# A four-layer graph network on one core: attention applied to h before the weights, and two layer-norm means moved to VectorE

### Which function is being tuned?

```python
h = jnp.maximum(_layernorm(x, axis=-1), 0.0)
x = x + _L0_gnn_ref(h, adj, ...)          # hypergraph convolutions, hidden width 512
h = jnp.maximum(_layernorm(x, axis=-1), 0.0)
x = x + _L1_gnn_ref(h, adj, W, a)
h = jnp.maximum(_layernorm(x, axis=-1), 0.0)
x = x + _L2_gnn_ref(h, adj, ...)          # K = 3 steps of attention diffusion
h = jnp.maximum(_layernorm(x, axis=-1), 0.0)
x = x + _L3_gnn_ref(h, adj, ...)

def _L1_gnn_ref(hidden_state, adjacent_matrix, W, a):
    Wh = jnp.einsum('bsi,io->bso', hidden_state, W)
    Wh1 = Wh @ a[:OUT_F, :]
    Wh2 = Wh @ a[OUT_F:, :]
    e = jax.nn.leaky_relu(Wh1 + jnp.swapaxes(Wh2, 1, 2), negative_slope=0.2)
    attention = jnp.where(adjacent_matrix > 0.5, e, NEG_INF)
    attention = jax.nn.softmax(attention, axis=1)
    return jax.nn.elu(jnp.einsum('bst,bto->bso', attention, Wh))
```

### What was edited?

h of the second layer is multiplied by the attention first, from the side that gives the product transposed, and then by W, in the next round's first steps. The two dots with a become products with W a (spread over all partitions once, `va`), which VectorE takes from a copy of h that ScalarE writes to PSUM. The logits stay in PSUM; the slope part of the leaky relu is made by ScalarE and the maximum of both by VectorE. For the third and fourth layer norm VectorE subtracts the means; the relu there was and is applied at the copy of the transposed h. Bank assignments, the orders of the steps, some transfers and the weight preparation of the opening change as well. The diff, cut to its core:

```diff
-        q = sb("q", G, C)
+        prod = sb("prod", 2, D)
-        wh = sb("wh", G, D)
+        h1r = sb("h1r", G, D)
+        va = sb("va", 2 * D)
+        wh12r = sb("wh12r", G, 2)
...
# TensorE: transposes of h, h @ W and attention, before
-                transposes(S["h1_ready"], r.front, "h1", S["h1T_ready"], b)
-                split_product(bank("wh", g)[:, 0:D + 2], lambda a, c: h1Ts[a][:, g, c, :],
-                              lambda b, c: wl1s[b][:, c, :], KC,
-                              0, (S["h1T_lo"], r.front(2 * (g // 2) + 2))).then_inc(S["wh_ready"], 1)
...
-                product(bank_pair("att", g), lambda c: pT[:, g, :],
-                        lambda c: wh[:, g, :], 1).then_inc(S["att_ready"], 1)
...
+            def front_mix(r, b):
+                if b == 1:
+                    wait(pe, S["vqk_copied"], r.late(3))
+                for g in (2 * b, 2 * b + 1):
+                    pe.wait_ge(S["h1_ready"], r.front(g + 1))
+                    pe.wait_ge(S["pT_scaled"], r.front(g + 1))
+                    for c in range(KC):
+                        at = ((g % 2) * KC + c) * P
+                        last = product(bank("yA", b)[:, at:at + P], lambda k: h1r[:, g, c * P:(c + 1) * P],
+                                       lambda k: pT[:, g, :], 1)
+                    last.then_inc(S["h1T_ready"], 1)
...
+                split_product(bank_pair("att", g), lambda a, c: h1Ts[a][:, g, c, :], lambda b, c: wl1s[b][:, c, :], KC,
+                              0, (S["h1T_lo"], r.front(2 * (g // 2) + 2))).then_inc(S["att_ready"], 1)
...
# ScalarE
-            def keep_wh(r, g):
-                act.wait_ge(S["wh12_ready"], r.front(G))
-                scaled(wh[:, g, :], bank("wh", g)[:, 0:D], rs[:, 1, g:g + 1]).then_inc(S["wh_kept"], 1)
+            def leaky_part(r, b):
+                act.wait_ge(S["q_ready"], r.front(2 * b + 2))
+                scaled(pT[:, 2 * b:2 * b + 2, :], logits(b), SLOPE).then_inc(S["qs_ready"], 2)
...
-                centre(2, x2, h, b, r.mid, S["nm2_ready"], S["h2_ready"])
-                centre(3, x3n, h, b, r.late, S["nm3_ready"], S["h3_ready"])
+                centre(1, x1, bank("hp", b).rearrange("p (g d) -> p g d", g=2), b, r.front, S["nm1_ready"], S["hp_ready"], 2 * b)
...
# VectorE
-                dve.scalar_tensor_tensor(pT[:, s, :], q[:, s, :], SLOPE, q[:, s, :], ALU.mult,
-                                         ALU.max).then_inc(S["lz"], 2)
+                dve.wait_ge(S["qs_ready"], r.front(2 * b + 2))
+                dve.tensor_tensor(pT[:, 2 * b:2 * b + 2, :], logits(b), pT[:, 2 * b:2 * b + 2, :],
+                                  ALU.max).then_inc(S["lz"], 2)
...
+            def front_dots(r, b):
+                dve.wait_ge(S["hp_ready"], r.front(2 * b + 2))
+                for g in (2 * b, 2 * b + 1):
+                    for k, done in enumerate((S["dot_a"], S["dots_ready"])):
+                        if g > 0:
+                            dve.wait_ge(done, r.front(g))
+                        dve.tensor_tensor_reduce(prod[:, k, :], va[:, k * D:(k + 1) * D],
+                                                 bank("hp", b)[:, (g % 2) * D:(g % 2 + 1) * D], 1.0, 0.0, ALU.mult,
+                                                 ALU.add, wh12r[:, g, k:k + 1]).then_inc(done, 1)
...
-                dve.reciprocal(rz[:, s], zsum[:, s]).then_inc(S["rz_ready"], 2)
+                dve.reciprocal(rz[:, s], zsum[:, s]).then_inc(S["rz_a"], 2)
+                dve.wait_ge(S["rz_a"], r.front(2 * b + 2))
+                dve.tensor_tensor(rz[:, s], rz[:, s], rs[:, 1, s], ALU.mult).then_inc(S["rz_ready"], 2)
...
-                spread_about(2, x2, b, r.mid, S["st2"], S["ag2"], S["nm2_ready"])
+                centred(2, x2, h, b, r.mid, S["st2"], S["ag2"], S["h2_ready"])
...
-                spread_about(3, x3n, b, r.late, S["st3"], S["ag3"], S["nm3_ready"])
+                centred(3, x3n, h, b, r.late, S["st3"], S["ag3"], S["h3_ready"])
# centred, unchanged and now called:
                 for g in gs:
                     dve.wait_ge(ag, value(g + 1))
                     dve.tensor_scalar(dst[:, g, :], src[:, g, :], mv[:, layer, g, 0:1], None, ALU.subtract, ALU.add,
                                       accum_out=unread[:, layer, g:g + 1]).then_inc(done, 1)
...
# TensorE's order: the product with W leads the next round, the mixing ends this one
                 if r.has_front:
                     front_w1(r, 0)
+                if past.has_front:
+                    front_att(past, 0)
+                    front_att(past, 1)
+                if past.has_mid:
+                    mid_az(past, 2)
+                    mid_az(past, 3)
+                if past.has_front:
+                    front_att(past, 2)
+                    front_att(past, 3)
...
+                if r.has_mid:
+                    mid_az(r, 0)
+                if r.has_front:
+                    front_mix(r, 0)
+                if r.has_mid:
+                    mid_az(r, 1)
+                if r.has_front:
+                    front_mix(r, 1)
```

More of the change, by code:

```diff
@@ L74, in gnn_stack @@
     PAIRS = G // 2
-    FIRST_STEADY = 5
-    LAST_SHIFT = 3
+    FIRST_STEADY = 6
+    LAST_SHIFT = 4
     ATT = wqkT.shape[1] // 2
@@ L223, in gnn_stack @@
         S = {n: sem(n) for n in names}
[L225 to L228, removed]
+        BANK = {"u": (1, 2, 0, 3), "y": (1, 4), "s": (3, 4), "d": (2,), "c2": (5, 0), "b1": (0, 3), "att": (3, 5),
[3 rows of a table added]
         def bank(name, k=0):
@@ L293, in load_x @@
                 wait(sp, S["h0_ready"], r.front(G))
-                if not r.steady and r.i in (0, 1, 2, 3,):
-                    wait(sp, S["xb_ready"], r.front(G))
+                wait(sp, S["xb_ready"], r.front(G))
                 sp.dma_start(x_in[:], group(x, r.i + 1)).then_inc(S["x_loaded"], 16)
@@ L303, in hand_adj @@
                 wait(sp, S["ak_ready"], r.late(G))
+                if not r.steady and r.i in (GROUPS - 2, GROUPS - 1, GROUPS,):
+                    wait(sp, S["al_ready"], r.mid(G))
                 sp.dma_start(adj_l[:], adj_m[:]).then_inc(S["adj_l_loaded"], 16)
@@ L382, in first_rows, with third_rows, bias_rows @@
                 pe.wait_ge(S["deg_ready"], G)
-                spread_rows(ps[:, 5, :], raw_rows[:, 0:2 * D]).then_inc(S["a_spread"], 1)
+                spread_rows(ps[:, 6, :], raw_rows[:, 0:2 * D]).then_inc(S["a_spread"], 1)
+            def third_rows(r):
+                pe.wait_ge(S["dotted"], 2 * KC)
+                for k in range(2):
+                    for c in range(KC):
+                        last = spread(ps[:, 1, (k * KC + c) * P:(k * KC + c + 1) * P], att_cols[:, c, k:k + 1])
+                last.then_inc(S["va_spread"], 1)
             def second_rows(r):
-                pe.wait_ge(S["yT_lo"], r.front(G))
-                pe.wait_ge(S["w2_centred"], HC)
+                pe.wait_ge(S["x1_ready"], r.front(G))
                 spread_rows(ps[:, 7, :], raw_rows[:, 2 * D:4 * D]).then_inc(S["aw_spread"], 1)
-                spread_rows(ps[:, 6, 0:D], raw_bk).then_inc(S["aw_spread"], 1)
-                spread_rows(ps[:, 6, D:2 * D], raw_bv).then_inc(S["aw_spread"], 1)
+            def bias_rows(r):
+                pe.wait_ge(S["hT_hi"], r.front(2))
+                spread_rows(ps[:, 4, 0:D], raw_bk).then_inc(S["aw_spread"], 1)
+                spread_rows(ps[:, 4, D:2 * D], raw_bv).then_inc(S["aw_spread"], 1)
             def next_s(r, b):
                 if b == 0:
-                    wait(pe, S["p10_copied"], r.mid(G))
+                    wait(pe, S["z_ready"], r.front(G))
                 elif b == 1:
-                    if not r.steady and r.i == 0:
-                        wait(pe, S["x1_ready"], r.front(2))
+                    wait(pe, S["zb_ready"], r.mid(G))
                 for g in (2 * b, 2 * b + 1):
@@ L427, in front_w1 @@
                     pe.wait_ge(S["w1_ready"], 1)
[L428 to L434, removed]
+                if hc == 0:
+                    wait(pe, S["yT_lo"], r.front(2))
                 pe.wait_ge(S["yT_copied"], r.front(G))
@@ L478, in mid_p10 @@
                     pe.wait_ge(S["weights_lo"], 4)
-                    pe.wait_ge(S["cols_ready"], 5)
-                if g == 1:
-                    wait(pe, S["p2_copied"], r.mid(2))
+                    pe.wait_ge(S["cols_ready"], 4)
+                if g == 0:
+                    wait(pe, S["p2_copied"], r.mid(3))
+                elif g == 1:
+                    wait(pe, S["p2_copied"], r.mid(G))
                 elif g == 2:
-                    wait(pe, S["zb_ready"], r.mid(G))
+                    wait(pe, S["x1_ready"], r.front(2))
+                    if not r.steady and r.i == GROUPS:
+                        wait(pe, S["h3T_lo"], r.late(2))
                 elif g == 3:
-                    wait(pe, S["p10_copied"], r.mid(3))
+                    wait(pe, S["x1_ready"], r.front(G))
```

(163 more changed lines are left out.)

412 lines of the change are left out of this document (136 added, 276 removed), and 3 rows, old and new, of the table BANK.

### What did one profiled run look like?

How to read it: one execution, slowest core, us unless ns; L and a number is a source line. 1 busy time by engine, 2 the same in 40 slices (tenths; PEclk the granted TensorE clock), 3 DMA queues, 4 the chain that set the end, 5 groups by cost and what they waited for, 6 DMA issues and landing times.

```text
span 1476.2 us, 32698 instructions
## 1 busy us (share of the span) xinstructions
PE 1409.3 (95%) x8920; PEld 1268.5 (86%) x8920; DVE 1155.9 (78%) x4237; ACT 1125.7 (76%) x2538; POOL 963.6 (65%) x974
## 2 busy tenths in 40 slices
PE   7799999999999999999999999999999999999985
PEld 5688989888988888988988988988898988898875
DVE  5777787888787888787888787888788788878663
ACT  4467877877877887778887788887787787787765
POOL 4556666766766766766766766676766676766634
PEclk9799999999999999999999999999999999999998
DMA  3010011111011111111111101111101111101001
GB/s 122 22 37 22 23 51 51 49 36 45 27 44 50 50 36 43 37 34 50 50 43 36 50 21 50 50 43 36 50 21 50 50 44 34 50 23 48 29 29 50
DMA packets 75374, 62.06 MB, mean 42 GB/s; under 512 B 3013, under 2 KB 70985, under 8 KB 75338
## 3 DMA queue, kind: packets, MB, share of 16 engines
q1 hardware_dynamic: 75338, 61.63, 13.3%
HBM read 36.45 MB, written 16.78 MB: 36 GB/s over the span
## 4 chain that ended last, share of the span: by engine, by line
PE 82%; DVE 8%; issue 7%; ACT 1%; DMA 0%; DVEq 0%; POOL 0%; POOLq 0%; ACTq 0%; SPq 0%
PE ps L352 36%; PE ps L337 20%; PE ps L356 18%; PE ps L459 6%; DVE q L1503 2%; PE ps L405 2%; DVE p L1495 1%; DVE qmax L1515 1%; DVE pT L1531 1%; DVE yT_lo L1248 1%; DVE pT L1509 1%; DVE stats L1339 0%; DVE rz L1526 0%; PE ps L619 0%; DMA x_in<-in_x 0%
## 5 line engine op out<-in xcount | busy, mean ns | idle before, releaser
L782 ACT ACTIVATE p<-ps,rs 128x512 f32<-128x512 f32 (+1 forms) x256 | 148.1, 592 | 122.4 <-PE ps L356 93.9
L1126 POOL TENSOR_TENSOR x3n<-p,x 128x512 f32<-128x512 f32 x64 | 82.1, 1282 | 195.3 <-ACT p L859 144.3
L1066 POOL TENSOR_TENSOR rs<-var_e,neg_half 128x4 f32<-128x4 f32 x160 | 165.2, 1032 | 25.6 <-POOL var_e L1064 5.8
L1086 POOL TENSOR_TENSOR hT_lo<-hT,hT_hi 128x512 fp32r<-128x512 f32 x126 | 161.8, 1303 | 22.1 <-ACT hT_hi L801 22.1
L352 PE MATMUL ps<-wl_hi,h2T_hi 128*128 128x258 f32 (+1 forms) x512 | 149.0, 372 | 1.2 <-DVE h2T_lo L1252 0.8
L891 ACT ACTIVATE h<-x,nmean 128x256 f32<-128x256 f32 x256 | 116.4, 504 | 23.5 <-DVE nmean L1358 23.4
L352 PE MATMUL ps<-wl_lo,h2T_hi 128*128 128x258 f32 (+1 forms) x512 | 132.4, 340 | 0.0
L337 PE MATMUL ps<-p,alT 128*128 128x256 f32 (+1 forms) x512 | 131.8, 380 | 0.0
L356 PE MATMUL ps<-wl_hi,h2T_lo 128*128 128x258 f32 (+1 forms) x512 | 131.7, 339 | 0.0
L459 PE MATMUL ps<-ident,h 128*128 128x128 f32 x768 | 112.3, 275 | 6.1 <-ACT h L891 5.1
L1339 DVE BATCH_NORM_STATS2 stats<-x 128x6 f32<-128x256 f32 x256 | 109.1, 426 | 6.7
(11 more groups left out here) (178 smaller groups left out, 4522.7 us busy)
## 6 DMA issues: line engine op xcount, KB each, us to landing
x_in<-in_x SPq DMA_DIRECT2D x32, 512.0 KB, 4.1
out_x<-x SPq DMA_DIRECT2D x32, 512.0 KB, 3.1
adj_f<-in_adjT SPq DMA_DIRECT2D x32, 256.0 KB, 2.8
adj_m<-in_adjT SPq DMA_DIRECT2D x32, 256.0 KB, 2.8
adj_l<-adj_m SPq DMA_DIRECT2D x32, 256.0 KB, 2.3
vqk<-in_l_wk SPq DMA_DIRECT2D x3, 256.0 KB, 5.2
x<-in_w2T SPq DMA_DIRECT2D x1, 512.0 KB, 6.0
x<-in_w1T SPq DMA_DIRECT2D x1, 512.0 KB, 6.8
```

Source lines behind the costliest of these rows:

```text
L782: return act.activation(dst, src, ACT.Copy, scale=scale)
L1066: pool.tensor_tensor(rs[:, layer, :], var_e[:, layer, :], neg_half[:], ALU.pow).then_inc(done, G)
L1086: pool.tensor_tensor(hTs[1][:, hc, :], hT[:, hc, :], hTs[0][:, hc, :], ALU.subtract).then_inc(S["hT_lo"], 1)
```

### How long did it take before?

| what | value |
|---|---|
| time | 1477.46 us (1475.7 to 1478.55) |
| profiled execution, its span | 1478.2 us, 1476.2 us |
| TensorE busy | 1409.3 us (95%) |
| VectorE busy | 1155.9 us (78%) |
| ScalarE busy | 1125.7 us (76%) |
| GpSimd busy | 963.6 us (65%) |
| chain that ended last, by engine | TensorE 82%, VectorE 8%, issue 7% |
| from 700 to 745 us: TensorE, VectorE, ScalarE, GpSimd busy | 44.25, 36.83, 36.01, 31.04 us, granted clock 1.00 |

### What was predicted before the run?

TensorE bounds the kernel before; it sheds about 35 us net, but VectorE, gaining about 217 us, becomes the limit at some 44 us per round against 44.4, losing most of that. Predicted 1462 us, range 1434 to 1494.

### Did it help?

The edit saved 2.3% of the run time.

| | before | after |
|---|---|---|
| time, median | 1477.68 us (1475.7 to 1478.55) | 1442.24 us (1440.67 to 1443.69) |
| ratio | | 0.9766, interval 0.9754 to 0.9778 |
| profiled span | 1476.2 us | 1439.5 us |

What follows compares the result with a forecast made beforehand.

Steps and rivals of the forecast that it cites:

- TensorE is the path: Kernel before, 700 to 745 us: TensorE bounds it, busy 44.25 of 45 us; net about 35 us leaves, all on the path.
- The price of the transposes that go, 37 us: Second layer norm: eight transposes per round go, 256 of 768, a third of 112.3 us, so 37 us off TensorE.
- The wait ahead of the old attention product could go: TensorE's 29.1 us wait there can go too, since the product with W follows a round later behind other work.
- VectorE becomes the limit at some 44 us a round, and most of TensorE's gain is lost: Rounds after the change: VectorE limits at some 44 us, TensorE needs 42.5 us; most of TensorE's gain is lost.
- VectorE gain 217 us: VectorE's total busy time: gains about 217 us, to 1373 us, or some 43 us per round.
- The 256 dots: Added on VectorE: 256 columns each, 418 ns and an accumulator read of 83 ns, 128 us.
- The 256 mean subtractions: Added on VectorE: over 256 columns, estimated at 0.48 us and the accumulator read each, 143 us.
- the small negations: On VectorE: two thirds of them go, saving 25 us.
- A round of 44.4 us before: Kernel before: a round takes about 44.4 us, 43.6 us of it TensorE work.
- ScalarE has slack: ScalarE loses about 3 us per round and has slack.
- The new opening may give a few us: Opening of the kernel: its new form may give a few us.

### Why the prediction had the direction right and the size wrong

**Main cause of the gain.** TensorE has less to do, and the new order lets it do that almost without waiting. With eight idle transposes a round put back into the new kernel it took 1465.38 us against 1442.24: 23.1 of the 35.4 us gained are the price of this much work, two thirds. For the rest only the traces speak. Between 250 and 1300 us TensorE stood idle 18.7 us in the old kernel, 0.78 us a round, all of it waiting for the last step of the second layer's softmax; in the new one it stood idle 3.5 us, 0.14 a round, and that wait is gone. The opening gave some 10 us back. A round became 1.54 us shorter, 42.20 us in place of 43.74: TensorE is idle 0.64 us less in it and busy 0.90 us less, and of the 0.90 the transposes are 0.72 (23.1 / 32).

**TensorE is the path: right, but not alone.** The work put back cost 90 ns for each of 256 transposes, the same step at which transposes follow one another in its timeline, so nothing hid it. VectorE is nearly as critical, as shown below.

**The price of the transposes that go, 37 us: too high.** I took a third of the busy time of a group of 768 transposes, 112.3 us, which is 146 ns for each. Between busy neighbours one costs 90 ns, as four of them in 0.36 us show, so 23.1 us for the 256. The busy time of a TensorE group is no price. The Trainium skill has a warning of this kind in "Perfetto Trace Analysis", in the note at its head on judging how close a kernel is to roofline: matmul busy time is a bad metric, because matmuls are pipelined. The runs agree: four VectorE operations a round added to the new kernel raised TensorE's busy time from 1381.0 to 1409.2 us with the same 8924 matmuls.

**The wait ahead of the old attention product could go: right.** Idle time ahead of the product of the attention with h, which takes that product's place, was 3.3 us, where it had been 29.1. Fewer transposes alone do not bring this: with six of eight left out of the old kernel it became 7.1 us faster, where 90 ns for each would give 17.3, and the wait for the softmax stayed at 19.0 us.

**VectorE becomes the limit at some 44 us a round, and most of TensorE's gain is lost: the step that failed.** I had VectorE gain 217 us; it gained 130.4. The terms that were mis-sized are the two large ones. The 256 dots: 128 us forecast, 90.0 measured. The 256 mean subtractions: 143 us forecast, 110.2 measured. I had multiplied mean lengths and added 83 ns for each accumulator read; in fact a dot starts 0.34 us after the one before and the read lies inside it. The hint stood in the trace of the old kernel: a group of 128 operations with a mean of 344 ns, 44.0 us by the product, had 36.7 us of busy time. These two terms were 71 us too high; the small negations, which fell by 2.3 us and not by 25, take 23 of that back. The rest of the gap of 87 us is spread over groups that the forecast left alone, the attention's penalty among them (24.2 to 14.4 us), and over operations that overlap a neighbour of another group. VectorE is 93% busy at 42.2 us a round (979.7 of 1050 us), about 39.4 us, and fits.

**A round of 44.4 us before: wrong, and the direction was in part luck.** The old kernel took 43.74 us a round (1355.8 us for 31). By that, a limit of 44 us a round would have meant a slightly slower kernel, so most of the 15.5 us that were forecast came from the misread round.

**Yet VectorE came close: partly right.** Four more VectorE operations a round, added to the new kernel, cost 30.7 us for 45.2 us of added busy time. It has about half a microsecond a round left, so the two engines are now nearly balanced. Whether less work on VectorE would make this kernel clearly faster stays open: with half of the dots left out it was 4.8 us faster, but VectorE's busy time fell by only 11.4 us.

**ScalarE has slack: true on average, of little use.** It lost 68.9 us of busy time, 2.2 us a round where 3 were forecast. With the means of the third and fourth layer norm given back to ScalarE the new kernel took 1504.7 us, 62.5 more. There its list, which runs in order, stands 3.3 us a round waiting for negative means, and the VectorE operations that make them took 505 ns each, where they had taken 193 in the old kernel; the two were not separated. And the subtractions on VectorE alone, in the old kernel, cost 24.8 us (1501.42 against 1476.67). Each half without the other is slower than before, in the places tried; the gain needs both, in the order laid out for both.

**The new opening may give a few us: wrong.** TensorE was busy 10.1 us less in the first 130 us, 96.65 against 106.75, and the first round's mark, one fixed operation of VectorE, came 9.8 us later. Part of the reason stands in the chain of work from 40 to 95 us in the new kernel:

```profile
67.85 0.42 DVE zb L1259
68.31 0.42 DVE zb L1259
69.40 0.69 DVE yT_lo L1216
70.14 2.07 PE ps L357 x4
```

Once-only dots for the third layer's weights now stand on VectorE ahead of the low part that the next round's first product waits for: it starts at 70.14 us, where it had started at 64.11. In the old kernel these dots had run by 33 us. The clock may have a part too: from 65 to 70 us TensorE stood idle, and its granted clock was 0.50, the lower of its two levels (1.2 GHz); from 60 to 130 us the granted clock averaged 0.90, against 0.96 before. How much each of the two cost was not separated, and another order of the opening was not tried.

### What carries over to other kernels?

Price an added VectorE operation by the distance between the starts of two like it, or by busy time over count, not by its mean length plus its accumulator read. Price a matmul or transpose by the distance between two starts among busy neighbours. When an engine that sets the time gets less work, look for the wait that ends last beside it: here transposes cost their full price only in the kernel whose order moved the waiting product behind other work, and in the old order about two fifths of it came through.

### What was not expected of the hardware?

A VectorE operation on two columns, the negation of two means, takes 0.17 us or 0.95 us in the same round. VectorE's instance from the timeline of the new kernel, and GpSimd's operations beside it:

```profile
732.60 0.95 DVE L1335 TENSOR_SCALAR nmean<-mv 128x2 f32<-128x2 f32 x1
...
735.89 0.17 DVE L1335 TENSOR_SCALAR nmean<-mv 128x2 f32<-128x2 f32 x1
```

```profile
732.23 1.29 POOL L1085 TENSOR_TENSOR alT<-zb,adj_m 128x512 f32<-128x512 f32 x1
733.48 1.30 POOL L1104 TENSOR_TENSOR res<-xb,h 128x512 f32<-128x512 f32 x1
```

The long one starts inside a GpSimd operation and ends at 733.55, as that one ends (733.52); the short one starts while GpSimd is idle. Of the 64 in this kernel 32 took over 0.3 us; each of these started inside a GpSimd operation and ended within 0.04 us of that one's end, and 31 of the other 32 started outside any. The 64 average 544 ns, where 192 of them had averaged 193, so dropping two thirds saved 2.3 us in place of the 25 forecast. The Trainium skill, "SBUF — State Buffer", section "Who interferes with whom", has a rule for it: VectorE and GpSimd share a pair of ports; where a VectorE instruction runs in a mode that uses both, whoever issues first holds the pair for the whole instruction while the other fully blocks, and a `tensor_scalar` without an accumulator can enter such a mode. The trace agrees, with 0.95 us against 0.17.
